# Softmax denominators from blocks that GpSimd adds in pairs

### Which function is being tuned?

```python
# L0_attn_ref: 2 x 1024 tokens, 32 query heads on 8 key heads, head size 32
scores = jnp.einsum('bhgtd,bhkd->bhgtk', qg.astype(jnp.float32), k.astype(jnp.float32)) / math.sqrt(DH)
scores = jnp.where(causal[None, None, None], scores, jnp.finfo(jnp.float32).min)
attn = jax.nn.softmax(scores, axis=-1).astype(x.dtype)
ctx = jnp.einsum('bhgtk,bhkd->bhgtd', attn, v)
out = ctx.reshape(b, H, t, DH).transpose(0, 2, 1, 3).reshape(b, t, E)
return out @ Wo.T
...
x = x + _layernorm(_L0_attn_ref(_layernorm(x, axis=-1), ...), axis=-1)
x = x + _layernorm(_L0_ffn_ref(_layernorm(x, axis=-1), ...), axis=-1)
```

### What does the change do?

GpSimd adds two probability blocks of the same query tile, and TensorE multiplies the sum with ones, once for both. Tiles with an odd number of blocks keep their first block alone, which is multiplied with ones as before. The additions of a batch are issued one batch later, each after the mask instructions of the blocks up to its place; the products of the sums stand at the head of the weigh stretch of two batches later. The emptying of a bank, the inversion and the scaling move one batch later. An exponential into a ring slot also waits until that slot's block has been added. The sums have six buffers.

```diff
+UNIT_PAIRS = [(s, s + 1) for l in range(UT) for s in range(l * (l + 1) // 2 + (l + 1) % 2, (l + 1) * (l + 2) // 2, 2)]
+def pairs_in(g):
+    n = len(UNIT_PAIRS)
+    return [(u * n + i, u, a, b) for _, u, s in blocks_of(g) for i, (a, b) in enumerate(UNIT_PAIRS) if b == s]
+def pairs_begun(G):
+    u, s = divmod(G, BB)
+    return u * len(UNIT_PAIRS) + sum(a <= s for a, _ in UNIT_PAIRS)
+def alone(s):
+    return all(s not in p for p in UNIT_PAIRS)
...
-                for x, lhs in ((0, v), (1, ones[:])):
+                for x, lhs in ((0, v), (1, ones[:]))[0:2 if alone(s) else 1]:
...
+            def weigh_pair(n, u, a, b):
...
+                pe.wait_ge(sum_ok, n + 1)
+                for h in range(GQ):
+                    last = nc.tensor.matmul(AV[bank % 2][h * DH:(h + 1) * DH, 1, l % 2, :], ones[:],
+                                            psum[n % SUM_RING][:, h * P:(h + 1) * P],
+                                            start=False, stop=final, skip_group_check=True)
+                last.then_inc(den_done, 1)
...
+                for b in pairs_in(g - 2):
+                    weigh_pair(*b)
                 for b in av:
                     weigh(*b)
...
+                if G >= RING:
+                    wait(act, sum_ok, pairs_begun(G - RING))
                 nc.scalar.activation(p32[:, G % RING, :], ST[G % ST_RING][:], ACT.Exp,
...
-                act.wait_ge(av_done, u * BB + base(2 * a + 2))
-                wait(act, norm_ok, u - 1)
+                act.wait_ge(den_done, u * len(UNIT_PAIRS) + sum(b < base(2 * a + 2) for _, b in UNIT_PAIRS))
+                wait(act, c_lo, u - 1)
...
-                for u, a in bank_ended(g - 1):
+                for u, a in bank_ended(g - 2):
                     empty(u, a)
...
+            def add(n, u, a, b):
+                G = u * BB + b
+                pool.wait_ge(exp_done, G + 1)
+                if a == base(tile_of(a)):
+                    pool.wait_ge(mask_done, u * UT + tile_of(a) + 1)
+                wait(pool, den_done, n - SUM_RING + 1)
+                nc.gpsimd.tensor_tensor(psum[n % SUM_RING], p32[:, (G + a - b) % RING, :], p32[:, G % RING, :], ALU.add)\
+                    .then_inc(sum_ok, 1)
...
-                for G, u, s in blocks_of(g):
+                sums = pairs_in(g - 1)
+                for i, (G, u, s) in enumerate(blocks_of(g)):
                     if s == base(tile_of(s)):
                         mask(G, u, s)
-                u, q = divmod(g - 3, NQ)
+                    if i % 2 == 1 and sums:
+                        add(*sums.pop(0))
+                for pair in sums:
+                    add(*pair)
+                u, q = divmod(g - 4, NQ)
```

More of the change, by code:

```diff
@@ L485 @@
 MAX_LEAD = NQ + 2
-RING, ST_RING, M_RING = 2 * QB, 3, 3
+RING, ST_RING, M_RING, SUM_RING = 2 * QB, 3, 3, 6
+UNIT_PAIRS = [(s, s + 1) for l in range(UT) for s in range(l * (l + 1) // 2 + (l + 1) % 2, (l + 1) * (l + 2) // 2, 2)]
 def base(l):
@@ L526, in phase_attention @@
         kst = sb("kst", [P, 3, T], F16)
+        psum = [K.work[:, RING * QW + 4 * T + i * QW:RING * QW + 4 * T + (i + 1) * QW] for i in range(4)]
+        psum += [sb(f"psum{i}", [P, QW], F32)[:] for i in range(SUM_RING - 4)]
         ones = sb("ones", [P, DH], F32)
@@ L545, in phase_attention @@
         st_done, exp_done, mask_done, av_done = (sem(n) for n in ("st_done", "exp_done", "mask_done", "av_done"))
+        sum_ok, den_done = sem("sum_ok"), sem("den_done")
         cu_ok, den_ok = sem("cu_ok"), sem("den_ok")
@@ L550, in phase_attention @@
         block = ctx.enter_context(nc.Block())
-        FIRST, LAST = -MAX_LEAD, NQUADS + 1
+        FIRST, LAST = -MAX_LEAD, NQUADS + 2
         def context_of(u, half):
@@ L651, in weigh @@
                 bank = u * 4 + l // 2
-                first, final = s == base(l) and l % 2 == 0, s == base(l + 1) - 1 and l % 2 == 1
+                first = s == base(l) and l % 2 == 0
                 pe.wait_ge(exp_done, G + 1)
@@ L663, in weigh @@
                                                 p32[:, G % RING, h * P:(h + 1) * P],
-                                                start=(first and x == 0), stop=(final and x == 1),
-                                                skip_group_check=True)
+                                                start=(first and x == 0), stop=False, skip_group_check=True)
                 last.then_inc(av_done, 1)
+            def weigh_pair(n, u, a, b):
+                l = tile_of(b)
+                bank = u * 4 + l // 2
+                final = b == base(l + 1) - 1 and l % 2 == 1
+                pe.wait_ge(sum_ok, n + 1)
[4 more added lines that the diff above has]
+                last.then_inc(den_done, 1)
             def rows(u, G):
@@ L734, in _ @@
                     exps(*b)
-                u, q = divmod(g - 4, NQ)
+                u, q = divmod(g - 5, NQ)
                 if q == 0 and 0 < u <= UNITS:
@@ L776, in _ @@
                     block_max(*b)
-                u, q = divmod(g - 2, NQ)
+                u, q = divmod(g - 3, NQ)
                 if q == 0 and 0 < u <= UNITS:
```

### What did one profiled run look like?

One profiled execution on the slowest core, in us unless ns is written; L12 is line 12 of the kernel. 1 busy time (PEld: TensorE's weight loads), 2 busy tenths in 40 slices (PEclk: granted clock), 3 DMA queues, 4 the chain that ended last, 5 costly groups with the idle time before them and its releaser, 6 DMA issues.

```text
span 2525.9 us, 48208 instructions
## 1 busy us (share of the span) xinstructions
PE 2331.9 (92%) x20416; PEld 1279.5 (51%) x20416; DVE 1345.2 (53%) x2028; ACT 855.9 (34%) x1379; POOL 719.5 (28%) x511
## 2 busy tenths in 40 slices
PE   6598969999999997897499999999999999999998
PEld 3254537777777763443144444444444543444443
DVE  5444247666777641656566666666666669200011
ACT  3211105677777672233233323333333222100000
POOL 1432231222222221334333333333333334200000
PEclk9799978999999998999699999999999999899999
DMA  4231132122112201221332332233222375613110
GB/s 167 94 104 63 50 80 85 36 53 52 44 37 52 52 21 43 84 84 59 83 79 55 84 76 76 59 84 76 71 63 72 97 201 125 231 51 123 34 34 34
DMA packets 118199, 193.59 MB, mean 77 GB/s; under 512 B 16160, under 2 KB 83488, under 8 KB 115072
## 3 DMA queue, kind: packets, MB, share of 16 engines
q1 hardware_dynamic: 117984, 190.50, 26.2%
HBM read 139.86 MB, written 50.07 MB: 75 GB/s over the span
## 4 chain that ended last, share of the span: by engine, by line
PE 45%; DVE 3%; DMA 1%; issue 1%; POOL 1%; SPq 0%; ACT 0%; DVEq 0%; POOLq 0%; ACTq 0%
PE d_ps L1213 31%; PE d_ps L1239 14%; DVE d_side L1452 1%; DVE d_side L1450 1%; DVE d_side L1462 1%; DVE region L1467 1%; DMA d_side<-in_down_sz 1%; POOL d_side L1603 0%; DMA d_side<-in_gu_sz 0%; SPq L1135 0%; POOL d_side L1598 0%; POOL d_side L1585 0%; DVE d_side L1400 0%; ACT region L1321 0%; SPq L1108 0%
## 5 line engine op out<-in xcount | busy, mean ns | idle before, releaser
L1213 PE MATMUL d_ps<-region,d_side 128*128 128x512 f16 (+1 forms) x3696 | 800.4, 380 | 30.1 <-DVE d_side L1400 30.1
L1213 PEld LDWEIGHTS d_ps<-region,d_side 128*128 128x128 f16 (+1 forms) x3696 | 370.1, 100 | 460.3 <-DVE d_side L1400 30.5
L1239 PE MATMUL d_ps<-region,d_side 128*128 128x512 f16 (+1 forms) x2112 | 467.0, 384 | 12.2 <-DVE region L1467 12.1
L754 DVE TENSOR_REDUCE b_mpart<-b_m 128x4 f32<-128x512 f32 x576 | 357.3, 685 | 176.2 <-PE b_m L644 176.1
L700 ACT ACTIVATE region<-b_st,k_score 128x512 f32<-128x512 f32 x576 | 349.1, 696 | 88.1 <-PE b_st L631 87.1
L1239 PEld LDWEIGHTS d_ps<-region,d_side 128*128 128x128 f16 (+1 forms) x2112 | 206.5, 98 | 272.5 <-DVE region L1467 21.8
L662 PE MATMUL b_av<-region,held 128*32 128x128 f32 x4608 | 233.7, 275 | 0.0
L662 PE MATMUL b_av<-region,b_ones 128*32 128x128 f32 x4608 | 231.3, 273 | 0.0
L644 PE MATMUL b_m<-b_kst,b_qst 96*128 96x128 f16 x2304 | 230.7, 226 | 0.6 <-DVE b_mpart L754 0.6
L631 PE MATMUL b_st<-b_qst,b_kst 98*128 98x512 f16 x576 | 219.3, 385 | 5.6 <-ACT region L700 5.4
L644 PEld LDWEIGHTS b_m<-b_kst,b_qst 96*128 96x128 f16 x2304 | 174.5, 100 | 85.5 <-DVE b_mpart L754 17.4
(11 more groups left out here) (142 smaller groups left out, 2118.1 us busy)
## 6 DMA issues: line engine op xcount, KB each, us to landing
d_side<-in_gu_sz SPq DMA_DIRECT2D x80, 256.0 KB, 6.7
h_rows<-d_side SPq DMA_DIRECT2D x60, 256.0 KB, 2.5
d_side<-h_rows SPq DMA_DIRECT2D x6, 2304.0 KB, 13.7
b_qst<-q_rows SPq DMA_DIRECT2D x48, 256.0 KB, 4.3
d_side<-in_down_sz SPq DMA_DIRECT2D x43, 256.0 KB, 5.5
d_side<-in_gu_q SPq DMA_DIRECT2D x20, 512.0 KB, 6.0
a_xin<-in_x SPq DMA_DIRECT2D x16, 512.0 KB, 6.4
q_rows<-a_rhl SPq DMA_DIRECT2D x64, 128.0 KB
```

The costliest lines, as they stand in the source:

```text
L754: nc.vector.tensor_reduce(mpart[:, :, l, s - base(l)], M[G % M_RING][:].rearrange("p (h c) -> p h c", h=GQ), AX.X, ALU.max).then_inc(m_red, 1)
L1213: last = nc.tensor.matmul(bank(e, j)[0:w, :], wc[c % 2][:, j, a, k, 0:w], K.X[:, 4 * b:4 * b + 4, FACTOR[j], x, k, :], start=(j in OPENS a ...
L1239: last = nc.tensor.matmul(D[i % 4][:, h * 512:(h + 1) * 512], hs[i // 4 % 2][0:w, c, a, cols], wd[0:w, c, b, h * 512:(h + 1) * 512], start ...
```

### How long did it take before?

| what | value |
|---|---|
| time, median of 3 runs | 2529.44 us (2529.07 to 2529.93) |
| the profiled execution, time / span | 2527.69 us / 2525.9 us |
| TensorE matmuls busy | 2331.9 us (92%) |
| VectorE busy | 1345.2 us (53%) |
| ScalarE busy | 855.9 us (34%) |
| GpSimd busy | 719.5 us (28%) |

### Faster or slower?

Run time went up by 0.73%.

| kernel | median | ratio to the kernel before, 95% interval |
|---|---|---|
| before | 2529.26 us (2527.53 to 2529.93) | |
| changed | 2547.17 us (2545.31 to 2550.42) | 1.0073 (1.0056 to 1.0091) |

The change makes the kernel slower by 17.9 us. The profiled execution has a span of 2548.6 us; at 2550.42 us it was the longest of the four, so the readings of its trace come out some 3 us above the median.

What follows compares the result with a forecast made beforehand. TensorE, 118.88 of 120 us busy in the attention, was taken to set the pace. Saving 56 us less 46 of stalls gave 10 net; with a little hope in overlapping stalls, 2516 us was predicted, range 2486 to 2553.

Steps and rivals of the forecast that it cites:

- GpSimd's additions touch TensorE only through their results: Attention stage: GpSimd's added work, 29 us in a unit of about 32, costs TensorE only stalls, some 2.9 us per unit.
- no other engine is close: Attention stage, 540 to 660 us: TensorE, busy 118.88 of 120 us, sets the pace and no other engine is near it.
- The worth of the removed products: TensorE's products with ones: 256 of 576 go at 0.22 us each, saving 56 us.
- the forecast 3.5: TensorE's work per unit in the attention: 3.5 us less from the removed products with ones.
- The waits for sums: Head of TensorE's weigh stretch: stalls behind masks and long operations, with PSUM's later emptying, some 2.9 us per unit, 46 us.
- An addition's length: GpSimd's 128x512 addition: estimated at 1.2 us from 2.37 us for a 128x1024 operation; 16 per unit, 19 us.
- The tail: End of the attention: the extra batch costs 2 us or less.
- The way in which it could end slower: Additions of 1.4 us or waiting behind the divisor's DMA: GpSimd stalls TensorE 5 us per unit, about 2553 us; slower 0.33.

### Why was the prediction wrong?

The prediction was 2516 us, faster, with a range of 2486 to 2553 us; the kernel takes 2547.17 us and is slower. The time is inside the range and the direction is not.

**The main cause.** Taking out 256 products with ones is worth 39.7 us: with the additions left out and all else as in the change, the kernel took 2488.55 us against 2528.2. The additions take back more than that, in two parts. With the additions made but not awaited by TensorE it took 2522.15 us, 33.6 us more. With TensorE waiting for the sums, as the change does, it takes 2547.17 us, another 25.0. The sum, -39.7 + 33.6 + 25.0 = +19 us, is the measured slowdown of 17.9 within the 1 us by which the runs of the kernel before differ between the sets of runs. The split holds for this order of steps, as the parts cover each other: without the two small operations of VectorE named next, the changed kernel took 2529.16 us, 18.0 less.

**The step that failed: that GpSimd's additions touch TensorE only through their results.** The prediction counted the additions' time on GpSimd and TensorE's waits for sums, and took no other engine to be close, VectorE with its 84 of 120 us included. VectorE splits the row of maxima into halves with two 128x32 operations that take 0.18 and 0.19 us when GpSimd is quiet. In the changed kernel they took 1.30 and 1.22 us, each until an addition ended. Ahead of the transpose of that row TensorE then waited 1.2 us in a unit for the reductions queued behind them; with the sums in time, or not awaited, it was 1.9 us, where it had been 0.34 us before the change.

The runs that show it have the additions moved ahead of the masks. There, leaving these two operations out took the kernel from 2527.91 to 2493.1 us, 34.8 us; the same cut in the kernel before saved 10.6. So about 24 us come from the additions holding up these two, if the 10.6 are taken as the operations' own cost. By the units it is more: fifteen units took 499.4 us with the two operations and no additions, 499.2 us with all additions and without the two, and 534.0 us with both. These are figures of the kernel with the additions first; in the one that does not await the sums, whose 33.6 us they are to explain, the cut was not made. There TensorE's matmuls waited 28.7 us ahead of the transposes, against 1.6 us without additions: 27 us more.

The Trainium skill's page "SBUF — State Buffer", section "SBUF: two separate sides", says that GpSimd shares one pair of SBUF ports with VectorE under an exclusive lock, held for a whole instruction, against VectorE's 2-port perf modes and, where the GpSimd operation reads SBUF, its operations with two SBUF inputs. By that rule the second of the two operations, with two SBUF inputs, must wait and the reductions, which read PSUM, must not; the trace agrees, 193 to 1216 ns for the one and 685 to 683 ns for the other. The first has one SBUF input and waited too, 181 to 1301 ns; no run shows in which mode it ran.

A hint was in the trace of before. There the first of the two operations took 1.16 us, as it met GpSimd's 128x1024 multiplication and ended with it, and the second, behind it, 0.19 us:

```profile
703.10 2.37 POOL L807 TENSOR_TENSOR region<-region 128x1024 f32<-128x1024 f32 x1
...
704.34 1.16 DVE L763 TENSOR_SCALAR b_maug<-b_negm 128x32 f16<-128x32 f32 x1
...
705.54 0.19 DVE L765 SCALAR_TENSOR_TENSOR b_maug<-b_negm,b_maug 128x32 f16<-128x32 f32 x1
```

The prediction's sum has no term for it.

**The worth of the removed products.** 56 us were forecast, 0.22 us each; 39.7 came. In the run without additions TensorE's busy time in a unit fell from 35.3 to 31.7 us, near the forecast 3.5. Of the fifteen units five went from 36.0 to 32.6 us, and the first and the last came down by 2.4 and 2.9. The other eight went from 36.0 to only 34.2. In these VectorE also has a 128x1024 operation with two SBUF inputs, for the output weights. It took 1276 ns before and 3.22 us in that run, where it began 0.23 us after GpSimd's 128x1024 multiplication. TensorE then stood 0.86 us for a reduction of the score maxima behind it. Eight times 1.6 us are 13 of the 16 us that are missing. So the claim that no other engine is close failed here too, by VectorE. ScalarE has an operation of 1.16 us in the same eight units, and no run separates the two.

The same units are the long ones in the changed kernel: 37.4 us or more each, and 36.4 in units without this operation, against 36.0 for both before. VectorE's 128x1024 operation took 2137 ns there.

**The waits for sums.** Forecast 2.9 us per unit, 46 us; they cost 25.0 us, 2547.17 against 2522.15. The mechanism was right: with the additions moved ahead of the masks the kernel took 2527.91 us, 19.3 less, and TensorE's idle time in wait for a sum fell from 56.8 + 31.5 to 3.8 + 3.3 us (matmuls and weight loads counted apart, so partly the same time). The size was not. Why it is smaller was not isolated; that the cut of the two small operations gave 34.8 us with the sums in time and 18.0 us with them late says that part of it is covered by the stalls of VectorE.

**Two errors that cancel.** The saving was put 16 us too high and the waits for sums 21 us too high. By the measured sizes of these two terms alone, -39.7 + 25.0, the kernel would have been 15 us faster, close to the 13 us of the forecast. That is luck; the term that was left out, 33.6 us, turns the sign.

**An addition's length.** Estimated at 1.2 us from the 128x1024 operations, measured 1.27. The Trainium skill's page "GPSIMD Engine Reference", section "Elementwise — side-by-side cycle accounting", gives about 2.6 cycles an element at 1.2 GHz for such an operation, which would be an estimated 1.11 us for 512 elements; the measured 1.27 us decides.

**The tail.** It was forecast at 2 us or less and grew by 9.7 us, from 42.2 to 51.9 us between the last transpose of the maxima and the last PSUM copy. There TensorE has no scores for maxima to make, its batches are shorter, and it waits for additions in the order of the change. The timeline of the changed kernel at the end shows TensorE stopped at each sum:

```profile
982.66 0.42 PE L695 MATMUL b_av<-b_psum,b_ones 128*32 128x128 f32 x8 [1.07 <-POOL b_psum L846]
...
983.79 4.95 POOL L846 TENSOR_TENSOR region<-region 128x512 f32<-128x512 f32 x4
...
983.88 0.42 PE L695 MATMUL b_av<-b_psum,b_ones 128*32 128x128 f32 x8 [0.80 <-POOL b_psum L846]
```

With the additions ahead of the masks the tail was 43.9 us, 1.7 more than before, so the forecast 2 us hold for sums that come in time. The other 8 us are part of the 25.0 us; with the sums not awaited at all the tail was 40.9 us. They are not waiting alone: TensorE's granted clock was 0.81 from 948 to 956 and from 972 to 980 us and 0.83 from 980 to 988, where the kernel before had 1.00 up to 964 us. At 948.01 and at 985.44 us the 48 records of six blocks' products with the values took 2.80 us each, in place of 1.49 at the full clock.

**The way in which it could end slower** was put as additions of 1.4 us or more behind the divisor's DMA, 2553 us. The time came near that, but not by that way: an addition took 1.27 us, and GpSimd waited 8.9 us in all for that DMA, less than the 13.8 us of before. That the time lies in the range at all rests on this upper end, which was set for another mechanism.

### What carries over to other kernels?

When work is moved onto GpSimd, list what VectorE reads and writes in SBUF during that time, however small: a 0.19 us operation that waits for a 1.27 us addition, with queued reductions and TensorE behind it, costs more than its own busy time shows. In an engine that works in order, put the work whose inputs are ready ahead of the work that waits for the running batch; here that move alone was worth 19.3 us. And before a saving on the busiest engine is booked in full, run the kernel with the replacement work left out: it gave 39.7 us here, not 56. Compare its units one by one, and not only their mean: five gave 3.4 us each and eight only 1.8.

### What did the runs show of the hardware that was not expected?

Two operations of VectorE in a row can each wait for an addition of their own. With additions back to back from 709.52 us in the changed kernel, the two that split the row of maxima (from 710.76, 1.30 us, and from 712.10, 1.22 us) ended one addition apart: VectorE got in where one addition ended, and its next operation waited out a whole further one. The waiting shows as busy time of VectorE, not as idle time, so VectorE's busy share rose from 83.96 to 85.63 us of 120 with no more work. The other direction exists as well: GpSimd's 128x1024 multiplication went from 2365 to 2858 ns in the mean, and took 3.35 us where it began at 719.30 while a 128x1024 operation of VectorE ran from 718.29 for 2.13 us.

TensorE's granted clock fell in short stretches of the runs whose wait ahead of the transpose was longest. In the kernel with the additions first these windows follow one another:

```profile
812.00:820.00 8.00, 5.73 (x110) 4.36 (x111) 6.52 (x10) 4.90 (x9) 4.35 (x4) 0.97 0.26 68
820.00:828.00 8.00, 7.94 (x120) 5.76 (x119) 7.71 (x10) 5.81 (x11) 7.18 (x5) 0.82 0.02 5
828.00:836.00 8.00, 7.94 (x176) 6.04 (x179) 5.92 (x10) 7.00 (x13) 8.00 (x9) 1.00 0.01 2
```

Below full speed the granted level is 1.2 GHz in place of 2.4, so 0.82 is a part of the 8 us at the lower level. TensorE had been idle for 2.3 us of the 8 us before. The window from 852 to 860 us had as little work, 5.79 us, and no fall in the next one. The changed kernel shows 1.00 in its windows from 540 to 900 us, and so does the run with the additions first and without the two operations; the run that doesn't await the sums shows 0.97 to 0.99.

What the lower clock cost can be read from units with and without such a fall. With the additions first, units without the 128x1024 operation of VectorE took 34.6 us where the clock stayed (492.99 to 527.62) and 36.2 us where it fell to 0.84 (527.62 to 563.85); without awaiting the sums it was 34.8 and 36.2 us. In units with that operation the difference was mostly 0.5 us or less. By these figures some 6 us each of the 33.6 and of the 34.8 us are the clock's, which is an estimate. In the attention of the changed kernel, from 404 us on, the clock fell only in the tail.
